# Computing part of a cross-attention's value projection inside the attention loop instead of in the merge after it

### What is the reference?

```python
kv_c = kv @ W_kvc                                  # latents, 512 rows x 256
q_c = q @ W_dq
q_nope = (q_c @ W_uq); q_rope = _rope(q_c @ W_qr)
k_nope = (kv_c @ W_uk); v = (kv_c @ W_uv); k_rope = _rope(kv_c @ W_kr)
scores = (q_nope . k_nope + q_rope . k_rope) * scale
scores = jnp.where(good[:, None, :, :], scores, NEG)
attn = jax.nn.softmax(scores, axis=-1)
out = jnp.einsum('bhqk,bkhd->bqhd', attn, v).reshape(b, lq, H * HD)
return out @ W_o
```

### Which lines change?

In the second half, the last four units of `contexts` each compute `values` of four heads for the first six batches (384 of 512 columns), whose weighted latents are final by then: two heads between `keys` and `scores`, two between `scores` and `turn_probabilities`. ScalarE copies the results over `qr`, whose first six batches are no longer needed. The weights come through four buffers of their own, loaded behind the last store of latents. `merge` of the second half computes only the last two batches (128 columns), and splits the early columns from `qr` and the late ones from the bank, in two instructions each on ScalarE and VectorE. `qr` now lives through `merge`; `y` is dropped and the sum is written into `x`. In both halves the first pass of the product with `W_o` waits for each head's split by itself, not for the last head's ahead of the pass.

```diff
+EARLY_B = (UNITS - SLOTS) // 2
...
+                if early:
+                    for h in range(XH):
+                        if h >= SLOTS:
+                            sp.wait_ge(s.v_done, h - SLOTS + 1)
+                        sp.dma_start(wv[h % SLOTS][:], d.head_v[h]).then_inc(v_in[h % SLOTS], 16)
...
+                def take_values(h):
+
+                    act.wait_ge(s.v_done, h + 1)
+                    act.activation(qr[:, 0:EARLY_B, h, :], ps[LAT[h % 2]][:, 0:EARLY_B * LQ].rearrange("p (b q) -> p b q", q=LQ), ACT.Copy)\
+                        .then_inc(s.v_taken, 1)
...
                     act.activation(k2[:, 0], kr[:], ACT.Copy).then_inc(s.kr_hi, 1)
+                    if early and not latents:
+                        for h in range(4 * k, 4 * k + 2):
+                            take_values(h)
                     act.wait_ge(s.shifted, u + 1)
                     act.activation(sc[:], sc[:], ACT.Exp).then_inc(s.exp_done, 1)
+                    if early and not latents:
+                        for h in range(4 * k + 2, 4 * k + 4):
+                            take_values(h)
...
+                def values(h):
+
+                    pe.wait_ge(v_in[h % SLOTS], (h // SLOTS + 1) * 16)
+                    if h >= 2:
+                        pe.wait_ge(s.v_taken, h - 1)
+                    for c in range(CC):
+                        mm = pe.matmul(ps[LAT[h % 2]][:, 0:EARLY_B * LQ], wv[h % SLOTS][:, c * P:(c + 1) * P], qa[:, c, 0:EARLY_B, h, :],
+                                       start=(c == 0), stop=(c == CC - 1))
+                    mm.then_inc(s.v_done, 1)
...
                     if more:
                         latents(u + 4, k % 2, range(0, 5))
+                    elif early:
+                        pe.wait_ge(s.out_taken, 2 * u + 2)
+                        pe.wait_ge(s.lat_taken, last + 2)
+                        for h in range(4 * k, 4 * k + 2):
+                            values(h)
                     scores(u)
                     if more:
                         latents(u + 4, k % 2, range(5, 14))
+                    elif early:
+                        for h in range(4 * k + 2, 4 * k + 4):
+                            values(h)
...
                 def split_values(h, i):
+                    part = lambda k, cols: oT[k][:, at(h), cols].rearrange("p h m -> p (h m)")
+                    if DONE_B:
+                        v.wait_ge(s.e_hi, h + 1)
+                        v.tensor_tensor(part(1, soon).rearrange("p (b q) -> p b q", q=LQ),
+                                        qr[:, 0:DONE_B, at(h), :].rearrange("p b h q -> p b (h q)"),
+                                        part(0, soon).rearrange("p (b q) -> p b q", q=LQ), ALU.subtract)
                     v.wait_ge(s.o_hi, h + 1)
-                    v.tensor_tensor(oT[1][:, at(h), :].rearrange("p h m -> p (h m)"), ps[4 + i][:],
-                                    oT[0][:, at(h), :].rearrange("p h m -> p (h m)"), ALU.subtract).then_inc(s.o_lo, 1)
+                    v.tensor_tensor(part(1, late), ps[4 + i][:, late], part(0, late), ALU.subtract).then_inc(s.o_lo, 1)
...
                 def take_values(h, i):
+                    part = lambda cols: oT[0][:, at(h), cols].rearrange("p h m -> p (h m)")
+                    if DONE_B:
+                        act.activation(part(soon).rearrange("p (b q) -> p b q", q=LQ),
+                                       qr[:, 0:DONE_B, at(h), :].rearrange("p b h q -> p b (h q)"), ACT.Copy).then_inc(s.e_hi, 1)
                     act.wait_ge(s.o_done, h + 1)
                     act.sem_inc(s.wv_free, 1)
-                    act.activation(oT[0][:, at(h), :].rearrange("p h m -> p (h m)"), ps[4 + i][:], ACT.Copy)\
-                        .then_inc(s.o_hi, 1)
+                    act.activation(part(late), ps[4 + i][:, late], ACT.Copy).then_inc(s.o_hi, 1)
...
-                        mm = pe.matmul(ps[4 + i][:], wv[i][:, c * P:(c + 1) * P],
-                                       qa[:, c, :, bass.ds(h, 1), :].rearrange("p b h q -> p b (h q)"),
+                        mm = pe.matmul(ps[4 + i][:, late], wv[i][:, c * P:(c + 1) * P],
+                                       qa[:, c, DONE_B:HALF_B, bass.ds(h, 1), :].rearrange("p b h q -> p b (h q)"),
                                        start=(c == 0), stop=(c == CC - 1))
...
-                pe.wait_ge(s.o_lo, XH + RING)
                 for n in range(2):
                     for h in range(XH):
+                        if n == 0:
+                            pe.wait_ge(s.o_lo, RING + h + 1)
                         pe.wait_ge(s.w_lo, n * XH + h + 1)
```

More of the change, by code:

```diff
@@ L317, in contexts @@
                        " kr_turn kr_raw kr_hi kr_lo q_hi q_lo gap_ready mask_ready score_done sc_part sc_read rowmax shifted exp_done"
-                       " rowsum inverse prob_ready turned pT_hi pT_lo kg_hi kg_lo out_done out_taken spare")
+                       " rowsum inverse prob_ready turned pT_hi pT_lo kg_hi kg_lo out_done out_taken spare v_in0 v_in1 v_in2 v_in3 v_done v_taken")
         pair = lambda n, s: [sb(n + "_hi", s, F32R), sb(n + "_lo", s, F32R)]
@@ L324, in contexts @@
         g_in = (s.g_in0, s.g_in1, s.g_in2, s.g_in3)
+        early = last == UNITS
+        v_in = (s.v_in0, s.v_in1, s.v_in2, s.v_in3)
+        wv = [sb(f"wv{i}", [P, CC * P]) for i in range(SLOTS if early else 0)]
         wkr = sb("wkr", [P, CC, P])
@@ L687, in _, with merge @@
                 each_step(pe, step)
-def merge(nc, ps, d, half, qa):
+def merge(nc, ps, d, half, qa, qr):
     with ExitStack() as ctx:
@@ L698, in merge @@
         s = semaphores(nc, ctx, f"m{half}", "wv_in0 wv_in1 wv_in2 wv_in3 wv_free w_in0 w_in1 w_in2 w_in3 w_hi w_lo w_used"
-                       " o_done o_hi o_lo x_in y_done y_ready y_st")
+                       " o_done e_hi o_hi o_lo x_in y_done y_ready y_st")
         pair = lambda n, s: [sb(n + "_hi", s, F32R), sb(n + "_lo", s, F32R)]
@@ L706, in merge @@
         x = sb("x", [P, TILES, D])
-        y = sb("y", [P, TILES, D])
+        DONE_B = EARLY_B if half else 0
+        late = slice(DONE_B * LQ, HT)
+        soon = slice(0, DONE_B * LQ)
         wv_in = (s.wv_in0, s.wv_in1, s.wv_in2, s.wv_in3)
@@ L754, in add_residual @@
                         v.wait_ge(s.y_done, n * TILES + t + 1)
-                        v.tensor_tensor(y[:, t, n * 512:(n + 1) * 512], ps[n * TILES + t][:], x[:, t, n * 512:(n + 1) * 512],
+                        v.tensor_tensor(x[:, t, n * 512:(n + 1) * 512], ps[n * TILES + t][:], x[:, t, n * 512:(n + 1) * 512],
                                         ALU.add).then_inc(s.y_ready, 1)
@@ L793, in _ @@
                     act.wait_ge(s.y_ready, (n + 1) * TILES)
-                    act.dma_start(rows(d.x1)[:, :, n * 512:(n + 1) * 512], y[:, :, n * 512:(n + 1) * 512]).then_inc(s.y_st, 16)
+                    act.dma_start(rows(d.x1)[:, :, n * 512:(n + 1) * 512], x[:, :, n * 512:(n + 1) * 512]).then_inc(s.y_st, 16)
                 act.wait_ge(s.y_st, 32)
@@ L1909, in program @@
         for half in range(2):
-            with nc.sbuf_tensor(f"a{half}_qa", [P, CC, HALF_B, XH, LQ], F32) as qa:
+            with nc.sbuf_tensor(f"a{half}_qa", [P, CC, HALF_B, XH, LQ], F32) as qa, \
+                    nc.sbuf_tensor(f"a{half}_qr", [P, HALF_B, XH, LQ], F32) as qr:
                 with ExitStack() as a:
                     sb = lambda n, s: a.enter_context(nc.sbuf_tensor(f"a{half}_{n}", s, F32))
-                    qr = sb("qr", [P, HALF_B, XH, LQ])
                     cst = named({"rope_q": sb("rope_q", [P, HT])})
@@ L1927, in program @@
                     contexts(nc, ps, d, half, qa, qr, ident[:], ctx_parts)
-                merge(nc, ps, d, half, qa)
+                merge(nc, ps, d, half, qa, qr)
         if "h" in stages:
```

### Where does the old version spend its time?

One profiled execution on the slowest core, in us unless ns is written; L12 is line 12 of the kernel. 1 busy time (PEld: TensorE's weight loads), 2 busy tenths in 40 slices (PEclk: granted clock), 3 DMA queues, 4 the chain that ended last, 5 costly groups with the idle time before them and its releaser, 6 DMA issues.

```text
span 3614.6 us, 60834 instructions
## 1 busy us (share of the span) xinstructions
PE 3328.5 (92%) x19772; PEld 2918.7 (81%) x19772; DVE 2231.4 (62%) x3588; ACT 1652.0 (46%) x3032; POOL 752.6 (21%) x888
## 2 busy tenths in 40 slices
PE   7999997799696999988599999999999999999987
PEld 6788676688666999945488878888889999999976
DVE  4466523466434666512767767777777777777786
ACT  3233322233121343311466655556665666666675
POOL 0144100144101322111133311111111111122211
PEclk9999998899598999889799999999999999999998
DMA  2433332343034554243377767777778888888887
GB/s 98 156 124 112 101 117 102 100 126 102 27 114 139 159 160 142 84 165 122 134 232 233 226 204 230 236 240 242 243 241 251 260 257 261 268 271 263 291 290 255
DMA packets 233999, 666.57 MB, mean 184 GB/s; under 512 B 26960, under 2 KB 78576, under 8 KB 233872
## 3 DMA queue, kind: packets, MB, share of 16 engines
q1 hardware_dynamic: 197504, 549.92, 45.2%
q0 software_dynamic: 34256, 110.81, 12.6%
q10 hardware_dynamic: 2112, 4.19, 0.3%
HBM read 593.47 MB, written 71.45 MB: 184 GB/s over the span
## 4 chain that ended last, share of the span: by engine, by line
PE 44%; DMA 3%; issue 2%; DVE 1%; ACT 1%; POOL 0%; SPq 0%; DVEq 0%; POOLq 0%; ACTq 0%
PE bank L1853 17%; PE bank L1855 10%; PE bank L1868 5%; PE bank L1870 5%; PE bank L1869 5%; DMA raw<-in_e_w 2%; PE bank L1840 2%; PE bank L1873 1%; PE bank L1872 1%; DVE e_gu_lo L1732 0%; DMA out<-e_y,e_sidx 0%; ACT e_gu_hi L1790 0%; DVE e_dn_lo L1732 0%; POOL tmp_slots L1717 0%; ACT e_dn_hi L1790 0%
## 5 line engine op out<-in xcount | busy, mean ns | idle before, releaser
L1853 PE MATMUL bank<-e_xT,e_gu_hi 128*128 128x512 f32 (+8 forms) x3696 | 769.0, 350 | 15.9 <-DVE e_xT L1739 7.6
L1853 PEld LDWEIGHTS bank<-e_xT,e_gu_hi 128*128 128x128 f32 x3696 | 614.1, 189 | 64.5 <-issue 13.1
L1732 DVE TENSOR_TENSOR e_gu_lo<-raw,e_gu_hi 128x1024 fp32r<-128x1024 f32 x468 | 563.8, 1225 | 118.0 <-ACT e_gu_hi L1790 113.4
L1790 ACT ACTIVATE e_gu_hi<-raw 128x1024 fp32r<-128x1024 f32 x468 | 485.3, 1054 | 120.7 <-DMA raw<-in_e_w 83.4
L1855 PEld LDWEIGHTS bank<-e_xT,e_gu_lo 128*128 128x128 f32 x3696 | 481.6, 191 | 14.6
L1855 PE MATMUL bank<-e_xT,e_gu_lo 128*128 128x256 f32 (+8 forms) x3696 | 486.8, 275 | 0.0
L1732 DVE TENSOR_TENSOR e_dn_lo<-raw,e_dn_hi 128x1024 fp32r<-128x1024 f32 x252 | 308.8, 1226 | 88.6 <-ACT e_dn_hi L1790 82.7
L1868 PE MATMUL bank<-e_dn_hi,e_hT 128*128 128x512 f32 x780 | 317.1, 407 | 5.4 <-POOL e_wcol L1697 5.4
L1870 PE MATMUL bank<-e_dn_hi,e_hT 128*128 128x512 f32 x780 | 309.3, 396 | 0.0
L1869 PE MATMUL bank<-e_dn_lo,e_hT 128*128 128x512 f32 x780 | 308.9, 396 | 0.0
L1790 ACT ACTIVATE e_dn_hi<-raw 128x1024 fp32r<-128x1024 f32 x252 | 265.3, 1053 | 26.0 <-DMA raw<-in_e_w 25.8
(11 more groups left out here) (304 smaller groups left out, 6140.0 us busy)
## 6 DMA issues: line engine op xcount, KB each, us to landing
raw<-in_e_w SPq DMA_DIRECT2D x720, 512.0 KB, 4.5
h_raw<-in_heads_w SPq DMA_DIRECT2D x96, 512.0 KB, 4.0
a_cT<-in_ctxT SPq DMA_DIRECT2D x32, 1024.0 KB, 6.6
q_hw<-in_head_w SPq DMA_DIRECT2D x32, 512.0 KB, 3.5
m_raw<-in_wo SPq DMA_DIRECT2D x64, 256.0 KB, 2.7
tmp_kvr<-c_row SPq DMA_DIRECT2D x32, 384.0 KB, 7.3
q_x<-in_x SPq DMA_DIRECT2D x8, 512.0 KB, 3.5
m_wv<-in_head_v SPq DMA_DIRECT2D x32, 128.0 KB, 2.0
```

Of the source, the lines that this page charges most:

```text
L1732: v.tensor_tensor(w_at(j)[1][:], raw_at(j)[:], w_at(j)[0][:], ALU.subtract).then_inc(s.w_lo, 1)
L1790: act.activation(w_at(j)[0][:], raw_at(j)[:], ACT.Copy).then_inc(s.w_hi, 1)
L1853: pe.matmul(out[:, :, 0:n], w[0][:, k, :], xT[:, k, :, 0:n], start=(k == 0), stop=False)
```

### How long did it take before?

| | before |
|---|---|
| time, median of 3 runs | 3622.82 us (3620.98 to 3629.08) |
| time of the profiled execution | 3616.26 us |
| its span | 3614.6 us |
| TensorE busy, share of the span | 3328.5 us, 92% |
| VectorE busy, share of the span | 2231.4 us, 62% |
| ScalarE busy, share of the span | 1652.0 us, 46% |
| mean granted TensorE clock | 0.952 |

### What happened to the run time?

New time over old: 0.9926, so faster.

The changed kernel takes 3594.7 us (median of 7 runs, 3584.11 to 3603.11) against 3620.98 us of the kernel before (7 runs, 3613.38 to 3629.08): a ratio of 0.9926 with a 95% interval of 0.9909 to 0.9942, so 26 us or 0.74% faster.

A forecast was written before the change was run, and what follows sets the result against it. Two stretches, the last context units and the second merge, run one after the other with nothing beside them, so their losses are the kernel's. Gains 17 + 12.5 + 2 = 31 us gave 3592 us, between 3579 and 3608.

The forecast's parts named there:

- The clock stays at or returns to 1.00, and a unit takes about 16.2 us.: Last four context units, second half: early values bring TensorE's clock back from 0.50; 21.7 us becomes 16.2, 22 us gained.
- The late weights: "I take off 5": Unit 12: first weights queue behind the last store of latents, so it may wait and lose its clock; 22 becomes 17.
- The cost of the early values, 5.7 us a unit.: Last four context units: 16 records of 384 columns at about 0.36 us each, 2.9 us in each of two gaps.
- The merge: TensorE's part shrinks to a quarter and VectorE's split becomes the limit, "15 gained, 2.5 back for a low clock".: Second merge: TensorE's 30.47 us quartered, VectorE's split takes 15 us for 16 heads; W_o product's low-clock start costs 2.5.
- The last head's wait, "about 1 us in each half": Before the W_o product in both halves: the wait for the last head's split goes, about 1 us each.
- The way to the other side: Gaps' work fails to restore the clock; units grow 2 to 3 us, ending near 3632; slower by over 0.2%: chance 0.02.

### Why the total came out right and its parts did not

The kernel became 26 us faster (3620.98 to 3594.7 us, interval 0.9909 to 0.9942), forecast were 31 us, and the range of 3579 to 3608 us held it. **The main cause is the second half's merge**: the stretch from its first value product to its first product with `W_o` fell from 32.0 to 16.1 us in the traces, and with the merge's part alone (a kernel that leaves out the early values) it was 15.7 us while the units stayed at 21 to 22 us at clock 0.50. Of those 15.9 us, 14.5 are the columns moved away: they stayed when the wait for the last head's split was put back. The four context units gave less, 6 to 12 us depending on the execution: from unit 12 to the merge 90.1 us before, and 83.9, 80.9 and 78.3 us in three kernels with the same unit code. That ranking rests on the traces. The total times do not give it: the merge's part alone gained 13.7 us (10 to 19) and the units' part alone 14.7 (10 to 23), some 5 of them, by its trace, in the two merges, where it too removes the wait for the last head's split.

- **"The clock stays at or returns to 1.00, and a unit takes about 16.2 us."** This is the step that failed. The clock did return, while the values ran, but it fell again once in each of units 12 to 15, so that in the changed kernel units 13 and 14 took 19.9 and 19.3 us at a mean clock of 0.76 and 0.77. In three other kernels with the same early values the fall came only at the end of unit 14, which took 16.3 to 16.4 us, as forecast; their unit 13 took 19.9, 19.9 and 17.0. What the sum missed is where the new work stands: it fills two of three waits, and between the second pair of values and the weighted sum TensorE still idles (1.58 us for the softmax, then, behind the turns, 0.74 us for the turned probabilities). In the trace TensorE was busy for 0.51, 0.00, 0.91 and 0.49 of four successive us, and in the next the clock fell from 1.00 to 0.50. When dropped products were put into just these waits, units 13 to 15 ran at 1.00 in 15.5 to 15.9 us, and the kernel took 3584.64 us, 10 us less than the changed one. That shows the idle time to be the cause and the early values' own length not to be.
- **The late weights: "I take off 5".** The cause was right. Unit 12 waited 2.82 us for them and lost its clock; with the first four loads moved to the start of the stage it took 17.83 instead of 21.75 us, so the price was 3.9, in one run. It is not this loss that slows the later units: with the dropped products unit 12 still lost its clock, and units 13 to 15 ran at 1.00.
- **The cost of the early values, 5.7 us a unit.** Right at 1.00 (2.79 us for eight records, 5.6 for sixteen), but half of them began at 0.50 and took 4.58 us for eight.
- **The merge: TensorE's part shrinks to a quarter and VectorE's split becomes the limit, "15 gained, 2.5 back for a low clock".** The length of 15 us was close (16.1), but not for the reason given. VectorE needs 0.84 us a head, 13.4 us for 16. TensorE did not shrink to a quarter of 30.47 us: it was busy for 13.0 of the 16.05 us, at a mean clock of 0.65, and waited 2.8 us for weights. The 2.5 us at the start of the product, which no row had shown, did not come in the changed kernel: from 992 to 996 us TensorE was busy without a break on value products, the clock rose to 1.00 there, and the product with `W_o` began at 1.00.
- **The last head's wait, "about 1 us in each half".** Too low: with it put back (one run), the first half lost 1.6 us and the second 3.0, of which 1.6 were a product that started at a lower clock. In the kernel before, the wait was 1.50 us in the second half, and the product behind it began at 1.00.

So errors of both signs partly cancelled: in the profiled execution the units gave 6.2 us where 17 were forecast, the merge 15.9 where 12.5 and 1 were, and the first half 1.8 where 1 was. The range was wide enough for what was left, which is luck as far as the units go, and no support for the forecast's picture of the clock. The way to the other side (no return of the clock, growing units) did not occur: even at 0.76 each of units 13 to 15 was shorter than before.

The Trainium skill's page "TensorE: Matmul & The Clock Gate", section "HAM oscillation — how this bites in real kernels", describes a kernel in which a wait in each tile drops the clock, so that the next tile starts at the low one. The trace agrees for units 13, 14 and 15, which begin with a record of 0.55 us where unit 12 began with 0.35. It differs in the wait: there it is a single one, for a DMA, and here the longest between the clock's rise in unit 13 and its fall was 1.58 us, for the softmax.

### What carries over to other kernels?

Work moved into TensorE's waits paid twice here: it was gone from the later stage, and it raised the clock of the stage that took it (0.50 to 0.76 and more). It kept the clock at 1.00 only when the last wait was filled as well. So look at the granted clock in short stretches, and place the work in the wait that precedes each fall, not only in the widest one. If no useful work is left for that wait, a dropped product there can cost less than it brings (here 10 us gained). And split a forecast by stages and test it by stages: the two parts built separately gained nearly the same in total time, and only the stretches in their traces showed what each had done.

### What was not expected of the hardware?

The same instructions kept the clock in one execution and lost it in another. In the kernel with the early values in the units and the merge as before, TensorE was busy for 0.95, 0.00, 0.78, 0.60 and 0.65 of five successive us around the softmax of unit 14, and the clock stayed at 1.00 to the unit's end:

```profile
949.00:950.00 1.00, 0.95 (x3) 0.20 (x2) 0.49 (x2) 0.70 (x2) 1.00 (x2) 1.00 0.23 59
950.00:951.00 1.00, 0.00 (x0) 0.00 (x0) 0.93 (x3) 0.50 (x2) 0.85 (x2) 1.00 0.24 80
951.00:952.00 1.00, 0.78 (x9) 0.79 (x10) 0.16 (x1) 0.12 (x1) 0.00 (x0) 1.00 0.40 123
952.00:953.00 1.00, 0.60 (x10) 0.46 (x8) 0.49 (x1) 1.00 (x4) 0.00 (x0) 1.00 0.00 0
953.00:954.00 1.00, 0.65 (x6) 0.68 (x7) 1.00 (x4) 0.43 (x2) 0.00 (x0) 1.00 0.00 0
```

That made 3 us of difference in one unit (16.39 against 19.30). What decides it is left open: no run here tells whether it is the moment at which the wait falls. Also, with the wait for the last head's split put back, a wait of 3.05 us in front of the `W_o` product cost 1.6 us beyond its own length: the product's first record took 0.80 us instead of 0.47, the product 88.9 us instead of 87.3. The wait of 1.50 us at the same place in the kernel before had no such price: its product took 87.4 us.
